# Keys loaded straight into per-head buffers that are cleared once

**Profile.** One profiled execution on the slowest core, in us unless ns is written; L12 is line 12 of the kernel. 1 busy time (PEld: TensorE's weight loads), 2 busy tenths in 40 slices (PEclk: granted clock), 3 DMA queues, 4 the chain that ended last, 5 costly groups with the idle time before them and its releaser, 6 DMA issues.

```text
span 315.7 us, 7718 instructions
## 1 busy us (share of the span) xinstructions
PE 227.6 (72%) x2026; PEld 160.3 (51%) x2048; DVE 232.1 (74%) x665; ACT 154.0 (49%) x276; POOL 150.3 (48%) x239
## 2 busy tenths in 40 slices
PE   0894725637697998889889888897552059999980
PEld 0462413325365755556556556555331049989880
DVE  2899997997979798998998998744536416665660
ACT  1572505002655656646446536697311038777650
POOL 5389570113534254446644564587646202444442
PEclk9999675895999999999999979999955559999996
DMA  6925799665025070521712510019900532323200
GB/s 186 128 40 141 177 188 306 147 133 155 27 55 120 8 168 6 125 51 40 167 28 63 118 38 4 4 50 329 295 36 33 168 89 65 90 76 86 85 27 10
DMA packets 26746, 32.07 MB, mean 102 GB/s; under 512 B 4656, under 2 KB 20597, under 8 KB 26624
## 3 DMA queue, kind: packets, MB, share of 16 engines
q1 hardware_dynamic: 24640, 28.05, 36.5%
q0 software_dynamic: 1504, 3.17, 3.0%
q10 hardware_dynamic: 576, 0.53, 0.6%
HBM read 20.96 MB, written 11.23 MB: 102 GB/s over the span
## 4 chain that ended last, share of the span: by engine, by line
DVE 27%; PE 19%; DMA 18%; issue 14%; SPq 10%; POOL 5%; DVEq 4%; ACT 1%; POOLq 0%; ACTq 0%
DVE top L913 6%; SPq L363 5%; PE ps_all L1458 4%; DMA QQ<-q_scr 4%; DMA m_scr<-shift 4%; DMA xs_scr<-rcd,slot 3%; DMA QQ<-m_scr 3%; PE ps_all L1467 3%; DVE w L859 2%; PE ps_all L1297 2%; DVE xh L842 2%; DMA probs<-xs_scr 1%; SPq L380 1%; DVE K L819 1%; DMA xs_scr<-zrow 1%
## 5 line engine op out<-in xcount | busy, mean ns | idle before, releaser
L913 DVE TENSOR_REDUCE top<-ps_all 128x8 f32<-128x512 f32 x128 | 81.8, 682 | 11.9 <-PE ps_all L1247 11.7
L681 ACT ACTIVATE probs<-ps_all 128x1024 f32<-128x1024 f32 x64 | 65.3, 1023 | 30.6 <-PE ps_all L1273 30.0
L540 POOL TENSOR_SCALAR_AFFINE_SELECT probs<-probs 128x512 f32<-128x512 f32 x64 | 41.5, 653 | 42.9 <-ACT probs L681 42.9
L627 POOL DMA_INDIRECT out<-probs x23 | 22.7, 987 | 40.4 <-DVE probs L1163 39.1
L1148 DVE TENSOR_TENSOR probs<-ps_all,cols 128x512 f32<-128x512 f32 x23 | 15.9, 692 | 24.5 <-PE ps_all L1458 18.0
L1271 PE MATMUL ps_all<-QQ,K 128*128 128x256 bf16 (+1 forms) x128 | 29.5, 282 | 5.0 <-DMA QQ<-m_scr 4.7
L504 POOL TENSOR_TENSOR w<-w 128x512 bf16<-128x512 f32 x12 | 16.6, 1386 | 30.5 <-DVE w L859 30.5
L1246 PE MATMUL ps_all<-K,QQ 128*128 128x512 bf16 (+1 forms) x43 | 17.9, 417 | 14.6 <-DVE top L913 12.0
L1247 PE MATMUL ps_all<-causal,ident_bf 128*128 128x256 bf16 x64 | 18.6, 291 | 12.8 <-DVE Kc L904 9.7
L1458 PE MATMUL ps_all<-probs,K 128*128 128x128 f32 x184 | 26.3, 288 | 0.4 <-issue 0.4
L1272 PE MATMUL ps_all<-QQ,K 128*128 128x128 bf16 (+1 forms) x128 | 25.6, 225 | 0.0
(11 more groups left out here) (192 smaller groups left out, 562.1 us busy)
## 6 DMA issues: line engine op xcount, KB each, us to landing
QQ<-q_scr SPq DMA_DIRECT2D x8, 512.0 KB, 5.2
q_scr<-w SPq DMA_DIRECT2D x16, 192.0 KB, 3.1
probs<-xs_scr SPq DMA_DIRECT2D x23, 129.0 KB, 2.1
QQ<-q_scr SPq DMA_DIRECT2D x8, 256.0 KB, 5.9
w<-in_w SPq DMA_DIRECT2D x1, 2048.0 KB, 8.7
k_scr<-w SPq DMA_DIRECT2D x8, 192.0 KB, 2.9
K<-k_scr SPq DMA_DIRECT2D x8, 192.0 KB, 2.9
x_sb<-in_x SPq DMA_DIRECT2D x4, 256.0 KB, 4.2
```

The source lines that it names most:

```text
L540: pool.affine_select(out=v, in_=v, compare_op=ALU.is_ge, fill=0.0, base=0, pattern=[[0, 4], [1, P]], channel_multiplier=-1).then_inc(s_sel, 1)
L627: pool.indirect_dma_start(out=out, out_offset=bass.IndirectOffsetOnAxis(ap=yg[v][:, C:C + 1].bitcast(U32), axis=0), in_=yg[v][:, 0:C], in_ ...
L681: act.activation(probs[:, k, :], pb(2 + 2 * (k % 2), 2), ACT.Exp).then_inc(s_exp, 1)
L913: dve.tensor_reduce(top[:, j, 8 * i:8 * i + 8], pb(at[i]).rearrange("p (g k) -> p g k", k=64), AX_X, ALU.max).then_inc(s_red, 1)
```

**Timings so far.**

| what | value |
|---|---|
| time, median of 3 | 318.51 us (318.06 to 319.15) |
| span of the profiled execution, first to last instruction | 315.7 us |
| busy share PE / DVE / ACT / POOL | 72% / 74% / 49% / 48% |
| chain that ended last: DVE / PE / DMA / issue / SyncE's queue | 27% / 19% / 18% / 14% / 10% |
| queue q1 (SyncE): packets, MB, share of 16 engines | 24640, 28.05, 36.5% |

**Computes.**

```python
xn = layernorm(x)
att  = softmax(causal(q(xn) @ k(xn).T / sqrt(8))) @ v(xn)     # 16 heads
attc = softmax(qc(xn) @ kc(ctx).T / sqrt(8)) @ vc(ctx)        # 64 context rows
x = x + tanh(g_xattn) * ((att + attc) @ Wp + bp)
t = layernorm(x); e = argmax(t-router)                        # 8 experts, 128 -> 512 -> 128
x = x + tanh(g_ffn) * gate * (relu(xn_e @ W1[e] + b1[e]) @ W2[e] + b2[e])
```

**Patch.** The three slots of K are cleared once in the prologue (zeros, and ones in the shift rows of each head) by `clear_keys`, each after what it held before is used. `load(b)` then writes each head's rows straight into its half of K[b % 3]: two transfers for each of the three runs of rows, with every second row and 512 bytes at a place. `pad_keys` is gone, and TensorE waits for the transfers (s_ldk) in place of the padding (s_pad). `load(0)` to `load(2)` wait for the clearing of their slot.

```diff
--- before.py
+++ after.py
@@ -322,6 +322,7 @@
                    (rpack[:], a["rpack"].partition_broadcast(P)),
                    (ctx_sb[:], a["ctx"].rearrange("(t p) c -> p t c", p=P))]
         NLD = 3
+        NLK = 6
 
         def dead_slots(eng, experts):
 
@@ -367,15 +368,16 @@
                 if not isinstance(b, int) or b >= 1:
                     sp.wait_ge(s_ldq, 16 * NLD * b)
                     sp.sem_inc(s_stand_sp, 1)
-                    sp.wait_ge(s_ldk, 16 * NLD * b)
+                    sp.wait_ge(s_ldk, 16 * NLK * b)
                     sp.sem_inc(s_stand_sp, 1)
-                if not isinstance(b, int) or b >= 1:
-                    sp.wait_ge(s_pad, 2 * b)
-                    sp.sem_inc(s_stand_sp, 1)
+                if isinstance(b, int):
+                    sp.wait_ge(s_pad, 2 * (b + 1))
                 for run in KRUNS:
-                    sp.dma_start(K0[run[0]:run[0] + run[2], :],
-                                 k_scr[bass.ds(b, 1), run[1]:run[1] + run[2]].rearrange("o r t -> r (o t)")
-                                 ).then_inc(s_ldk, 16)
+                    for h in range(2):
+                        sp.dma_start(K[run[0] + h:run[0] + run[2]:2, bass.ds(b % RING, 1), :, h, :]
+                                     .rearrange("r o n t -> r (o n) t"),
+                                     k_scr[bass.ds(b, 1), run[1] + h:run[1] + run[2]:2]
+                                     .rearrange("o r (n t) -> r (o n) t", n=NP)).then_inc(s_ldk, 16)
                 for run in QRUNS:
                     sp.dma_start(QQ[run[0]:run[0] + run[2], bass.ds(b % RING, 1)].rearrange("r o y n t -> r (o y) (n t)"),
                                  q_scr[bass.ds(b, 1), :, run[1]:run[1] + run[2], :]
@@ -810,15 +812,12 @@
 
         @block.vector
         def _(dve):
-            def pad_keys(b):
-
-                dve.wait_ge(s_ldk, 16 * NLD * (b + 1))
-                if not isinstance(b, int) or b >= RING:
-                    dve.wait_ge(s_stt, 8 * (b - RING) + 8)
+            def clear_keys(slot):
+
                 for h in range(2):
-                    dve.tensor_scalar(K[:, bass.ds(b % RING, 1), :, h, :].rearrange("p o n t -> p (o n) t"),
-                                       K0[:].rearrange("p (n t) -> p n t", n=NP), own_rows[:, h:h + 1],
-                                       one_rows[:, h:h + 1], ALU.mult, ALU.add).then_inc(s_pad, 1)
+                    dve.tensor_scalar(K[:, slot, :, h, :], K0[:].rearrange("p (n t) -> p n t", n=NP),
+                                      own_rows[:, h:h + 1], one_rows[:, h:h + 1], ALU.mult,
+                                      ALU.add).then_inc(s_pad, 1)
 
             def stats(c):
                 sl = slice(CT * c, CT * c + CT)
@@ -896,14 +895,21 @@
                     dve.tensor_copy(vc_all[:, 4:8, :], pb(6).rearrange("p (b c) -> p b c", b=4)).then_inc(s_vc, 1)
                     dve.wait_ge(s_bmm, 1)
                     dve.tensor_tensor(att_bias[:], pb(7)[:, 0:C], bp_bc, ALU.add).then_inc(s_abias, 1)
+                if c == 1:
+                    dve.wait_ge(s_zero, 4)
+                    dve.wait_ge(s_init, 32)
+                    clear_keys(0)
+                    dve.wait_ge(s_kcw, 16)
+                    clear_keys(1)
                 if c == 2:
-                    pad_keys(0)
 
                     dve.wait_ge(s_kcl, 16 * 3)
                     for h in range(2):
                         dve.tensor_scalar(Kc[:, :, h, :], Kc0.rearrange("p (n t) -> p n t", t=TC),
                                           own_rows[:, h:h + 1], one_rows[:, h:h + 1], ALU.mult,
                                           ALU.add).then_inc(s_kcpad, 1)
+                    dve.wait_ge(s_kcpad, 2)
+                    clear_keys(2)
             def reduce(hf, j):
 
                 g = 4 * hf + j
@@ -1058,8 +1064,6 @@
                         z_norm(b - 2)
                     if p1a and k == 1:
                         shift2(2 * b + 2)
-                    if p1b and k == 2:
-                        pad_keys(b + 2)
                     if prev and k == 3:
                         normalise(2 * b - 1)
                     if prev2 and k == 4:
@@ -1087,8 +1091,6 @@
                     if hf and j == 2:
                         shift2(hf - 1)
                 maxima(hf)
-                if hf == 0:
-                    pad_keys(1)
                 split(nchunk - 1, (hf,))
             dve.wait_ge(s_io, 6)
             dve.tensor_scalar(desc[:], iota[:, 0:E], -1.0, float(E), ALU.mult, ALU.add).then_inc(s_pre, 1)
@@ -1356,7 +1358,7 @@
                     if p1b and k >= 4:
                         if k == 4:
                             pe.wait_ge(s_ldq, 16 * NLD * (b + 3))
-                            pe.wait_ge(s_pad, 2 * (b + 3))
+                            pe.wait_ge(s_ldk, 16 * NLK * (b + 3))
                         pass1(2 * b + 4, b + 2, 0, k - 4)
                     if prev and k == 0:
                         if prev2:
@@ -1417,7 +1419,7 @@
             for hf in range(3):
                 if hf % 2 == 0:
                     pe.wait_ge(s_ldq, 16 * NLD * (hf // 2 + 1))
-                    pe.wait_ge(s_pad, 2 * (hf // 2 + 1))
+                    pe.wait_ge(s_ldk, 16 * NLK * (hf // 2 + 1))
                 if hf == 1:
                     pe.wait_ge(s_full, 3 * nchunk)
                     pe.wait_ge(s_v, nchunk)
```

**Outcome.** The kernel now needs 10.8% more time.

| | before | after |
|---|---|---|
| time, median | 318.83 us (318.06 to 320.68, 4 runs) | 352.87 us (352.49 to 354.07, 4 runs) |
| ratio, 95% interval | | 1.1081 (1.1032 to 1.1129) |
| span of the profiled execution | 315.7 us | 350.4 us (that execution's time: 352.49 us) |
| prologue, to the first pass 2 of batch 0 | 72.73 us | 88.35 us |
| from there to the fifth loop load (batch 7) | 97.9 us | 116.0 us |

The change made the kernel slower by 34 us, three times what was forecast. Of the 34.7 us between the two spans, 15.6 fall in the prologue, 18.1 in the loop and 1.0 behind it.

A forecast was written before the change was run, and what follows sets the result against it. The prediction took SyncE's in-order queue to bound the prologue and mostly VectorE the loop, with one wait for queries in batch 1. It summed 318.5 + 12 (prologue) + 0 (loop) = 330.5 us and predicted 330 us, range 321 to 338.

The forecast's parts named there:

- the sign: Whole kernel: slower, given a chance of 0.86, against 0.11 faster and 0.03 the same.
- three more issues a load cost 1.4 us: SyncE's queue in the prologue: three added issues cost 1.4 us a load, about 4 us for loads 0, 1 and 2.
- The mechanism of the queue: Prologue: SyncE issues in order, so a later load(0) and added issues move everything behind them in its queue.
- 768 packets of 512 bytes: DMA engines: a batch's keys take an estimated 3.6 us, of which 1 to 2 delay the queries behind them.
- The loop, forecast at -2 to +2 us: Loop: later queries eat nearly all of the VectorE gain, so its time changes by -2 to +2 us.
- queries that land 2.5 us later: Loop: the queries land about 2.5 us later and are already awaited in batch 1.
- VectorE's saved padding: VectorE on the chain: 1.44 us a batch removed, seven times about 1.4, or 10 us at best.
- The prologue, forecast at +12 us: Prologue: grows by about 12 us from the late first load, added issues and packets, some stalls absorbing the rest.
- held the first load back by 8 us: Prologue: load(0) waits for buffer 0's clear, starts near 41.4 instead of 33.3, and moves the queue behind it 8 us.
- The way to the other side: Whole kernel: stalls absorb all but 7 us of prologue delay, seven paddings leave the chain, 315.5 us; chance of faster 0.11.

**Why the prediction was wrong in its size.**

The forecast had the sign right and the time wrong: 330 us (321 to 338) against 352.87 measured.

**The main cause.** SyncE issues its transfers in order, and a key transfer of every second row takes it about twice as long to issue as one of consecutive rows. Six of them stand ahead of a batch's queries. The load is issued at the start of a loop body and TensorE needs its queries in the middle of the same body, so the longer issue becomes a wait of TensorE. With this alone put into the kernel before (padding kept, whole rows of 4 KB) the time went from 318.98 to 340.41 us; with six transfers of the same size but of consecutive rows it went to 322.76. The median issue was 660 ns in the one and 321 ns in the other. Of the 34 us of loss, 21.4 are thus the six transfers of every second row (3.8 of them because there are six and not three). The late first load is 7.5, by the run with its slot cleared earlier, and the pieces of 512 bytes about 3.0, by the run with rows of 4 KB. These add up to 31.9 us; the other 2 are not assigned.

**The step that failed: "three more issues a load cost 1.4 us".** It priced the new transfers by the old ones, 1.4 us for three of consecutive rows. Six of the new ones took 4.6 to 4.8 us in the prologue and 5.7 in the loop, so 3.3 and 4.3 us more, not 1.4. The mechanism of the queue was right; this term was sized at less than half in the prologue and at a third in the loop.

**Packets.** The forecast also gave 1 to 2 us a load to the 768 packets of 512 bytes that take the place of 96 rows of 4 KB, in the DMA engines. That was misplaced: the engines were busy as long as before (115.3 and 115.2 us each), and the queries landed no later after their last issue (5.6 to 6.0 us, against 6.0 and 6.6). With rows of 4 KB again and all else of the change kept the kernel took 349.83 us for 352.87, so the pieces are worth some 3 us, seen in the issues (747 to 700 ns at the median). The Trainium skill (DMA: Bandwidth & Descriptors, section "Anatomy of one DMA — SWDGE (gpsimd) path") calls the time to generate descriptors small and lets many be emitted before it shows, for GpSimd's path. On SyncE's queue here eight times the pieces in the key transfers cost 47 ns an issue, which agrees in kind. What the step of two rows costs was seen only in the runs.

**The loop, forecast at -2 to +2 us.** It had been taken as a draw between queries that land 2.5 us later and VectorE's saved padding. From the first loop load to the fifth, four batches, the time went from 78.8 to 94.9 us, +16.1, about 4 a batch, close to the 4.3 us that the issues grew. On the chain of this window the key issues take 22% and the landing of the queries 24%; before, the landing took 8% and VectorE's reductions led with 18%. With six transfers of consecutive rows, 1.3 us more a load, the same four batches took 82.7 us; with six of every second row, 3.6 more, 91.7: the time grows nearly as the issue does. The window by engine, before and after (length, then busy us and number of instructions of TensorE's matmuls, its weight loads, VectorE, ScalarE and GpSimd, then the granted clock, DMA share and GB/s):

```profile
91.80:170.60 78.80, 68.88 (x751) 45.45 (x762) 70.11 (x195) 45.95 (x81) 39.15 (x74) 1.00 0.34 78
```

```profile
109.40:204.30 94.90, 73.11 (x724) 47.85 (x722) 58.81 (x174) 44.13 (x78) 37.06 (x70) 0.86 0.27 65
```

VectorE has 11.3 us less work in the window, and the window is 16.1 us longer. About half of the 11.3 us is the padding (leaving out the padding alone took 5.4 us off VectorE in the same window); the rest is likely work that falls outside the two marks. The saving was real in itself: with the padding of five batches left out and three transfers kept, the kernel took 312.90 us for 318.13, 1 us a padding and not the 1.44 that the forecast took for every batch from the one where it was longest. But it is paid only while VectorE ends the wait, and behind the longer loads little of it shows. With loads of every second row, four batches took 92.0 us without the padding (rows of 4 KB, slot 0 cleared early) and 91.7 us with it (six transfers alone). The issues of the first are 0.35 us a load longer, 1.4 us in four, and its time only 0.3, so by this estimate about 1 us arrived; with short loads leaving out the padding made the same four batches 2.0 us shorter. Either is small beside the 16.1 us.

**The prologue, forecast at +12 us.** Measured +15.6. The forecast held the first load back by 8 us, until its slot is cleared, and that was right: it went from 33.29 to 41.26 us, and with slot 0 cleared earlier the kernel took 345.38 us for 352.87. To these 8 us come three loads at 3.3 us, less some 2 that stalls took up: load(1) starts 9.9 us late although what is ahead of it grew by 11.3, and load(2) 12.3 late where 13.2 would follow.

**The way to the other side,** 315.5 us if the queue's stalls absorb all but 7 us of the prologue's delay and all seven paddings come off the chain, failed on the same term: with issues this long the stalls absorbed some 2 us, and the queries took VectorE's place on the chain.

**What to carry to other kernels.**

Price a new transfer by a row of the same pattern, not of the same size: on an in-order queue the time to issue is a cost of its own, and it moves everything behind it. Ask what stands behind the lengthened load, and how much slack that has; here TensorE already waited for the queries of two loop loads before the change (1.8 and 0.6 us). Work taken off an engine counts only as long as that engine still ends the wait.

**What the runs showed of the hardware.**

- A transfer of every second row took SyncE 540 to 887 ns to issue (median 660), one of consecutive rows 282 to 777 (median 321), with the same rows, bytes and number of packets. In one load, transfers of 16 such rows were the cheapest (0.57 and 0.55 us), below those of 8 (0.67, 0.66) and 24 (0.84, 0.78): the cost does not simply follow the rows.
- The waits also cost clock. In the window above the granted clock fell from 1.00 to 0.86, and TensorE was busy 73.1 us for 68.9 with no more instructions (724 and 751 in the records). With the six transfers of every second row alone it was 72.4 us for 752 instructions, at a clock of 0.91. After a wait of 8.97 us TensorE ran at half speed (0.50, the level of 1.2 GHz), having run at full speed ahead of it:

```profile
109.50:113.50 4.00, 4.00 (x54) 2.93 (x51) 2.66 (x6) 3.16 (x6) 0.80 (x3) 1.00 0.22 65
122.70:126.40 3.70, 3.66 (x18) 2.40 (x18) 1.96 (x4) 1.02 (x1) 0.12 (x1) 0.50 0.01 4
```

The first busy time is that of TensorE's matmuls; in 3.7 us it did 18 of them at the lower clock, and 54 in 4.0 us at the higher. The two stretches are not the same mix: like for like, the product of 512 columns (L1248) lasted 0.38 us at the higher clock and 0.61 to 0.63 at the lower. The clock was 0.50 again behind the next wait, of 3.7 us (145.8 to 149.0 us). A late load is so paid twice, once as a wait and once as slower matmuls behind it.
